# A third set of context scores in its own buffer, and a row scaling done by ScalarE in place of VectorE

**Profile.** How to read it: one execution, slowest core, us unless ns; L and a number is a source line. 1 busy time by engine, 2 the same in 40 slices (tenths; PEclk the granted TensorE clock), 3 DMA queues, 4 the chain that set the end, 5 groups by cost and what they waited for, 6 DMA issues and landing times.

```text
span 1065.5 us, 15352 instructions
## 1 busy us (share of the span) xinstructions
PE 787.9 (74%) x5375; PEld 547.5 (51%) x5378; DVE 663.7 (62%) x1758; ACT 379.8 (36%) x923; POOL 311.7 (29%) x375
## 2 busy tenths in 40 slices
PE   7898899988998397867897998988963443255570
PEld 4674455566887286744454554554531222154460
DVE  3554776656886553256687887988859875812221
ACT  2342234331222022114675676668823331011110
POOL 1401000012331054255134323341132221067762
PEclk9999999998999589879898999999966565568876
DMA  8400000000000559842000000000048002034446
GB/s 332 131 1 1 0 1 1 1 1 1 1 1 30 183 180 291 251 155 69 2 6 7 2 12 1 2 2 2 2 175 354 0 1 79 5 78 80 80 70 148
DMA packets 30856, 72.85 MB, mean 68 GB/s; under 512 B 6807, under 2 KB 17752, under 8 KB 29405
## 3 DMA queue, kind: packets, MB, share of 16 engines
q1 hardware_dynamic: 22332, 56.67, 15.0%
q0 software_dynamic: 8448, 15.21, 7.6%
HBM read 57.69 MB, written 14.17 MB: 67 GB/s over the span
## 4 chain that ended last, share of the span: by engine, by line
PE 44%; DVE 26%; issue 12%; POOL 6%; ACT 6%; DMA 5%; SPq 1%; DVEq 0%; POOLq 0%; ACTq 0%
DVE attn_region L2060 4%; PE psum L712 4%; PE psum L1384 4%; PE psum L1834 3%; PE psum L1877 2%; PE psum L743 2%; PE psum L1121 2%; PE psum L1860 2%; POOL scratch L1782 2%; DMA ffn_region<-in_f_experts_dram 2%; PE psum L1061 2%; PE psum L1393 2%; ACT attn_region L1988 1%; PE psum L362 1%; DMA l_sums<-ffn_region,scratch 1%
## 5 line engine op out<-in xcount | busy, mean ns | idle before, releaser
L1988 ACT ACTIVATE attn_region<-attn_region 128x256 f32<-128x256 f32 x256 | 126.8, 497 | 35.2 <-DVE attn_region L2065 35.0
L1877 PE MATMUL psum<-ident,attn_region 128*128 128x128 f32 x640 | 106.7, 291 | 19.3 <-DVE scratch L2078 12.0
L2060 DVE CUSTOM_DVE_ANT_0 attn_region<-psum,attn_region 128x256 f32<-128x256 f32 x256 | 93.0, 419 | 35.7 <-PE psum L1860 30.1
L1877 PEld LDWEIGHTS psum<-ident,attn_region 128*128 128x128 f32 x640 | 69.3, 144 | 72.6 <-issue 58.4
L1434 DVE SCALAR_TENSOR_TENSOR scratch<-scratch,psum 128x256 f32<-128x256 f32 x36 | 15.2, 421 | 130.9 <-ACT scratch L1421 130.9
L201 POOL TENSOR_TENSOR ln_rstd<-ln_mv,minus_half 128x2 f32<-128x2 f32 x20 | 14.3, 713 | 227.3 <-DVE ln_mv L185 227.2
L712 PE MATMUL psum<-ffn_region,xT 128*128 128x512 f32 x128 | 61.7, 620 | 0.0
L2078 DVE COPY scratch<-psum 128x512 f32<-128x512 f32 x80 | 55.0, 688 | 6.9 <-PE psum L1877 6.4
L1782 POOL TENSOR_TENSOR scratch<-attn_region 128x512 f32<-128x512 f32 x16 | 20.3, 1271 | 131.0 <-ACT attn_region L1991 129.8
L2787 POOL DMA_INDIRECT l_sums<-ffn_region,scratch x32 | 50.6, 1580 | 26.4 <-DVE ffn_region L2912 19.5
L1898 PE MATMUL psum<-scratch,attn_region 128*32 128x128 f32 x1024 | 55.1, 287 | 0.9 <-ACT scratch L2004 0.9
(11 more groups left out here) (389 smaller groups left out, 1853.0 us busy)
## 6 DMA issues: line engine op xcount, KB each, us to landing
ffn_region<-in_f_experts_dram SPq DMA_DIRECT2D x33, 384.0 KB, 5.5
attn_region<-in_f_experts_dram SPq DMA_DIRECT2D x4, 3072.0 KB, 20.4
l_expert_rows<-prob SPq DMA_DIRECT2D x16, 256.0 KB, 4.4
ffn_region<-in_f_w_dram SPq DMA_DIRECT2D x1, 2048.0 KB, 11.4
attn_region<-in_l_wo_dram SPq DMA_DIRECT2D x1, 2048.0 KB, 20.0
attn_region<-in_l_w_dram SPq DMA_DIRECT2D x1, 1536.0 KB, 6.9
ffn_region<-in_f_gate_dram SPq DMA_DIRECT2D x1, 1408.0 KB, 6.6
attn_region<-in_l_w_dram SPq DMA_DIRECT2D x4, 256.0 KB, 5.0
```

The lines of the kernel that those rows point to most:

```text
L1877: ins = pe.transpose(l2_pt_ps[n % 2][:, t * P:(t + 1) * P], l2_prob[:, u % 2, t, g * P:(g + 1) * P], ident[:, :])
L1988: ins = act.activation(ps, ps, ACT.Exp, bias=l2_neg[:, u % 2, r, g:g + 1], accum_out=l2_sum[:, j, h:h + 1])
L2060: st.mark(dve.tensor_tensor_reduce(out=l2_prob[:, u % 2, g, r * S:(r + 1) * S], in0=l2_sc[g][:, r * S:(r + 1) * S], in1=l2_mask[:, b % 2, ...
```

**Old kernel.**

| what | value |
|---|---|
| time, median of 3 runs | 1077.6 us (1076.48 to 1078.52) |
| the profiled execution's own time, and its span | 1067.29 us, 1065.5 us |
| mean granted TensorE clock | 0.865 of full speed |
| TensorE matmul busy | 787.9 us, 74% |
| VectorE busy | 663.7 us, 62% |
| ScalarE busy | 379.8 us, 36% |
| GpSimd busy | 311.7 us, 29% |

**Task.**

```python
# third attention: 32 heads of 8 channels, x layer-normalised first
scores = einsum(q, k) / sqrt(d) + attention_mask       # 256 keys of x
w = softmax(scores);            attn = w @ v
a_scores = einsum(q, a_k) / sqrt(d)                    # 64 keys of the context
attn += (tanh(gate) * softmax(a_scores)) @ a_v
x = x + tanh(g) * (attn @ Wo)

# quantised layer
def activation_quant(x):
    scale = 127.0 / clip(max(abs(x)), 1e-5)            # one factor a row
    return clip(round(x * scale), -128, 127) / scale
y = activation_quant(rms_norm(xn)) @ weight_quant(gate_w).T
h = silu(gate) * up                                    # 704 wide
out = activation_quant(rms_norm(h)) @ weight_quant(down_w).T
```

**Modification.** The scores of the context turn get a buffer of their own, l2_cprob, in place of a half of the alternating one. Group 1 of the four transposed groups of a turn is copied out of PSUM by ScalarE; VectorE keeps group 3. The layer norm of the batch after next and its transposition move to other turns. In the quantised layer VectorE ends with the row factors, and ScalarE multiplies by the factor and adds the rounding constant in an instruction of its own.

```diff
@@ -1675,6 +1675,7 @@
         l2_cmax = attn_region.take([P, 2, H2 // 2])
         l2_sum = attn_region.take([P, TB, H2])
         l2_csum = attn_region.take([P, TB, H2])
+        l2_cprob = attn_region.take([P, NQ, BANK])
 
         s_l2_load = sem("l2_load")
         s_mask = [sem(f"mask_loaded_{k}") for k in range(2)]
@@ -1775,7 +1776,7 @@
                     pool.wait_ge(s_exp, EXP0 + 2 * u + r + 1)
                     if u > SELF or r:
                         pool.wait_ge(s_csum, 2 * (TB * b + j) + r)
-                    part = l2_prob[:, u % 2, :, r * HQ * SK:(r + 1) * HQ * SK].rearrange("p g (h k) -> p g h k", k=SK)
+                    part = l2_cprob[:, :, r * HQ * SK:(r + 1) * HQ * SK].rearrange("p g (h k) -> p g h k", k=SK)
                     width = SK // 2
                     while width > 1:
                         half = l2_halves[:, :, :, 0:width]
@@ -1791,10 +1792,10 @@
                 if b + 1 < B:
                     clamp_mask(pool, b + 1)
                 context_sums(b, 0)
+                if b + 2 < B:
+                    ln_gpsimd(pool, b + 2 + 4 * B)
                 if b + 1 < B:
                     prepare(b + 1)
-                if b + 2 < B:
-                    ln_gpsimd(pool, b + 2 + 4 * B)
                 context_sums(b, 1)
 
         def l2_attn_tensor(pe, turns):
@@ -1865,16 +1866,21 @@
                                             l2_akdiag[rows, c, :, :].rearrange("p h k -> p (h k)"), start=True, stop=True)
                 ins.then_inc(s_score, 1)
 
+            def out_waited(n):
+
+                if n % NQ == NQ - 1:
+                    pe.wait_ge(s_pt_b, n // NQ + 1)
+                else:
+                    pe.wait_ge(s_pt, TURN0 + (NQ - 1) * (n // NQ) + n % NQ + 1)
+
             def turn_probs(u, g):
                 n = NQ * u + g
                 pe.wait_ge(s_exp, EXP0 + 2 * u + g // 2 + 1)
                 if n >= 2:
-                    if n % 2 == 0:
-                        pe.wait_ge(s_pt, TURN0 + n // 2)
-                    else:
-                        pe.wait_ge(s_pt_b, n // 2)
+                    out_waited(n - 2)
+                probs = l2_prob[:, u % 2, :, :] if u % TU < SELF else l2_cprob
                 for t in range(BANK // P):
-                    ins = pe.transpose(l2_pt_ps[n % 2][:, t * P:(t + 1) * P], l2_prob[:, u % 2, t, g * P:(g + 1) * P], ident[:, :])
+                    ins = pe.transpose(l2_pt_ps[n % 2][:, t * P:(t + 1) * P], probs[:, t, g * P:(g + 1) * P], ident[:, :])
                 ins.then_inc((s_ptT, s_ptT_b)[n % 2], 1)
 
             def weigh(n):
@@ -1882,10 +1888,7 @@
                     return
                 u, t = n // NQ, n % NQ
                 b, j, k = u // BU, u % BU // TU, u % TU
-                if n % 2 == 0:
-                    pe.wait_ge(s_pt, TURN0 + n // 2 + 1)
-                else:
-                    pe.wait_ge(s_pt_b, n // 2 + 1)
+                out_waited(n)
                 if k == 0 and t == 0:
                     pe.wait_ge(s_l2_v_out, b + 1)
                     pe.wait_ge(s_o, O0 + TB * b + j)
@@ -1927,6 +1930,7 @@
                 project(0, a)
             project_values(0)
             scores(0)
+            turn(1)
             for u in range(B * BU):
                 b, v = u // BU, u % BU
                 if u + 1 < B * BU:
@@ -1934,8 +1938,6 @@
                 for g in range(NQ):
                     turn_probs(u, g)
                     weigh(NQ * u + g - 2)
-                    if g == 1 and v == 0 and b + 1 < B:
-                        turn(b + 1)
                 if b and v == 1:
                     turn_sums(b - 1, 1)
                 if b and v == 2:
@@ -1952,6 +1954,8 @@
                     turn_sums(b, 0)
                 if v == 7:
                     result(b, 0)
+                if v == BU - 1 and b + 2 < B:
+                    turn(b + 2)
             for n in (NQ * B * BU - 2, NQ * B * BU - 1):
                 weigh(n)
             turn_sums(B - 1, 1)
@@ -1987,15 +1991,18 @@
                         ps = l2_prob[:, u % 2, g, r * S:(r + 1) * S]
                         ins = act.activation(ps, ps, ACT.Exp, bias=l2_neg[:, u % 2, r, g:g + 1], accum_out=l2_sum[:, j, h:h + 1])
                 else:
-                    ps = l2_prob[:, u % 2, :, r * HQ * SK:(r + 1) * HQ * SK]
+                    ps = l2_cprob[:, :, r * HQ * SK:(r + 1) * HQ * SK]
                     ins = act.activation(ps, ps, ACT.Exp)
                 ins.then_inc(s_exp, 1)
 
             def evac(n):
-                act.wait_ge(s_ptT, TURN0 + n // 2 + 1)
+                if n % 2 == 0:
+                    act.wait_ge(s_ptT, TURN0 + n // 2 + 1)
+                else:
+                    act.wait_ge(s_ptT_b, n // 2 + 1)
                 if n >= NQ:
                     act.wait_ge(s_pv, PV0 + n - NQ + 1)
-                act.activation(flat(l2_probT[:, n % NQ, :, :]), l2_pt_ps[0], ACT.Copy).then_inc(s_pt, 1)
+                act.activation(flat(l2_probT[:, n % NQ, :, :]), l2_pt_ps[n % 2], ACT.Copy).then_inc(s_pt, 1)
 
             def products_out(b, j):
                 act.wait_ge(s_pv, PV0 + NQ * TU * (TB * b + j + 1))
@@ -2005,6 +2012,7 @@
 
             turn_evac(act, turns, xT)
             values_out(0)
+            turn_evac(act, turns, xT)
             for r in range(2):
                 exps(0, r)
             for u in range(B * BU):
@@ -2014,16 +2022,17 @@
                     products_out(b - 1, 1)
                 if v == TU:
                     products_out(b, 0)
+                evac(NQ * u + 1)
                 if u + 1 < B * BU:
                     exps(u + 1, 0)
                 if b + 1 < B:
-                    if v == 0:
-                        turn_evac(act, turns, xT)
                     if v == BU - 1:
                         values_out(b + 1)
                 evac(NQ * u + 2)
                 if u + 1 < B * BU:
                     exps(u + 1, 1)
+                if v == BU - 1 and b + 2 < B:
+                    turn_evac(act, turns, xT)
                 if u == 1:
                     f2_weights_scalar(act)
             products_out(B - 1, 1)
@@ -2052,8 +2061,8 @@
                     if u >= 2:
                         dve.wait_ge(s_ptT, TURN0 + 2 * u - 2)
                         dve.wait_ge(s_ptT_b, 2 * u - 2)
-                    if u >= 2 and (u - 2) % TU == SELF:
-                        dve.wait_ge(s_csum, 2 * ((u - 2) // TU + 1))
+                    if u >= TU and k == SELF:
+                        dve.wait_ge(s_csum, 2 * (u // TU))
                 if k < SELF:
                     settle(dve)
                     for g in range(NQ):
@@ -2068,7 +2077,7 @@
                     ps = heads(psum[:, 1:1 + NQ, :])
                     top_of = l2_cmax[:, r, :].rearrange("p (g h) -> p g h", g=NQ)
                     st.done(dve.tensor_reduce(top_of, ps, AX, ALU.max))
-                    dve.tensor_tensor(heads(l2_prob[:, u % 2, :, :]), ps, top_of.unsqueeze(3).to_broadcast([P, NQ, HQ, SK]),
+                    dve.tensor_tensor(heads(l2_cprob), ps, top_of.unsqueeze(3).to_broadcast([P, NQ, HQ, SK]),
                                       ALU.subtract).then_inc(s_shift, 1)
 
             def evac(n):
@@ -2127,9 +2136,9 @@
                 if v == TU:
                     inverse_sums(b, 0)
                 if b + 2 < B:
-                    if v == BU - 2:
+                    if v == TU:
                         ln_moments(dve, st, b + 2)
-                    if v == BU - 1:
+                    if v == TU + 2:
                         dve.wait_ge(s_ln_rstd, 4 * B + b + 3)
                         ln_apply(dve, b + 2, b + 2 + 25)
                 if (b, v) in weight_steps:
@@ -2155,7 +2164,6 @@
                 b, v = u // BU, u % BU
                 if u + 1 < B * BU:
                     shift(u + 1, 0)
-                evac(NQ * u + 1)
                 middle(b, v)
                 if u + 1 < B * BU:
                     shift(u + 1, 1)
@@ -2239,6 +2247,8 @@
         s_row_ss = sem("hidden_squares_summed")
         s_row_rms = sem("hidden_rms_ready")
         s_hn = sem("hidden_times_norm")
+        s_x_factor = sem("row_rounding_factor_ready")
+        s_h_factor = sem("hidden_factor_ready")
         s_h_scaled = sem("hidden_scaled_and_rounded")
         s_hq = sem("hidden_quantised")
         s_l3_load = sem("l3_load")
@@ -2467,8 +2477,11 @@
             act.activation(flat(l3_summary), bank(1, 2), ACT.Copy).then_inc(s_l3_sum_out, 1)
 
             def whole_rows(b):
-                act.wait_ge(s_x_scaled, b + 1)
+                act.wait_ge(s_x_factor, b + 1)
                 act.wait_ge(s_turned, turns.now())
+                for j in range(TB):
+                    act.activation(f2_xs[:, j, :], f2_xs[:, j, :], ACT.Copy, scale=row_q[:, j:j + 1], bias=ROUND).then_inc(s_x_scaled, 1)
+                act.wait_ge(s_x_scaled, TB * b + TB)
                 act.activation(flat(f2_xq), flat(f2_xs), ACT.Copy, bias=-ROUND).then_inc(s_xq, 1)
 
```

(10 more changed lines are left out.)

**Estimate beforehand.** The prediction took the third attention to be bound by a loop with no engine saturated, the quantised layer by VectorE. 1077.6 - 15 (third attention) - 7 (quantised layer) = 1055.6 us, range 1044 to 1070 us.

**After the run.** Change in run time: -2.5%.

| | before | after |
|---|---|---|
| time, median of 4 runs | 1078.06 us (1076.48 to 1079.88) | 1051.98 us (1049.07 to 1053.0) |
| ratio to before, 95% interval | | 0.9753 [0.9728, 0.9778] |
| span of the profiled execution | 1065.5 us | 1048.6 us |
| mean granted TensorE clock | 0.865 | 0.860 |

The account below looks back on a forecast made before the run.

Parts of the forecast that it names:

- A turn is a loop through VectorE: Third attention: next scores wait for VectorE's two passes; taking the copy out was part of 15 us, 0.4 for each of 40 turns.
- The turn from which the loop was read: Third attention, last batch, without projections: scores follow scores after 6.28 us, with 1.76 us between VectorE's two passes.
- VectorE's wait for GpSimd's sums is 3.4 us: Third attention: 3.4 us of VectorE waiting, ended by the own buffer, among some 26 us that can come back.
- ScalarE has the room for 40 more copies of 0.58 us: Third attention: ScalarE takes 23 us of copies in a 284 us stretch with 33.0 + 24.5 + 21.8 us idle.
- The feared way to a slower kernel: Third attention: exponentials held behind a copy, 0.15 us more a turn, quantised layer no faster: 1083.6 us; chance of slower 0.06.
- The quantised layer gains 9.3 us of VectorE's time less 2.3 us of waits: 7 us: Quantised layer: sixteen scalings leave VectorE, 9.3 us; 2.3 us given back at start, end and tanh waits; 7 us gained.
- one row of 4.2 us: Quantised layer: VectorE's idle time before its costliest group, taken to show that VectorE is hardly idle and bounds the layer.

**Why the prediction was right, and where it was not.**

The time came out at 1051.98 us for a forecast of 1055.6: 26.1 us gained where 22 were forecast. The main cause of the outcome is the third attention's 21.4 us (276.7 to 255.3 us), of which 10.9 to 12.6 us are the copy of one of four transposed groups that VectorE no longer makes between its two passes over the scores, and some 10 us are two stalls at batch ends that moving the layer norm ends. About 4 of these 10 us are TensorE at the lower level of its granted clock during the stalls. The quantised layer adds 4.5 us.

- *A turn is a loop through VectorE, and the copy of group 1 sits in it: the copy's removal gives most of 15 us.* The mechanism held; its size was forecast a little too high. With only the copy moved the third attention took 265.8 us, 10.9 us less than before; with only the copy put back it took 267.9, 12.6 us more than after; and an unrelated addition of 0.68 us at its place gave 14.2 us back. Per turn that is 0.27 to 0.32 us, not 0.4, out of a copy of 0.69 us, since TensorE's own work is nearly as long as the loop: in the last batch the chain after runs through TensorE alone, 5.90 us a turn. The turn from which the loop was read was also a special one. Of the 1.76 us between VectorE's two passes there the copy held 0.60 us, and 1.06 us were the scaling of a tile's output, which a plain turn does not have; in a plain turn of the same batch the second pass started 0.61 us behind the copy's start (753.62 and 754.23 us). A loop is read from several turns.
- *VectorE's wait for GpSimd's sums is 3.4 us, and the own buffer ends it.* This is the step that failed. The loss at the two batch ends was about 10 us: with only the copy moved, the two stretches of five turns that cross them took 74.4 us, and 64.7 with everything. The sizing counted one engine's idle row. The stall began further up, with GpSimd standing 6.56 us before an inverse root that VectorE delivered late, and its cost also lay in busy time: the two normalisations took 2.01 us beside GpSimd's sums and 0.73 us alone. It went on to TensorE, whose granted clock fell after it had stood idle: with only the copy moved, the first projection of the next batch and the scores behind it took 5.60 and 4.69 us at the two batch ends, where they take 3.13 us at full clock, 4.0 of the 9.7 us. The forecast has no term for the clock. And the buffer was not needed: with the scores back in the shared buffer and the norm moved, the two stretches still took 64.7 us; with the own buffer and the norm at its old place, 68.8. The forecast had spoken of the norm's move nowhere. Either part alone gains, the norm's move all of it. Of the last 4.1 us, 1.6 are the clock; what share of the other 2.5 is the slow normalisation and what is TensorE's later transposition was not separated. That the stall makes the clock fall is not proved either: at the first batch end it fell in all three kernels with the norm there, but also in one of the five with the norm moved, at a cost of 1.6 us; at the second it fell only with the norm at the end and the buffer shared.
- *ScalarE has the room for 40 more copies of 0.58 us.* Right. It stands idle 20.4 us before 120 copies where it stood 21.9 before 80, and 5.8 us before its exponentials where it stood 33.0. The feared way to a slower kernel, exponentials held behind a copy, did not appear.
- *The quantised layer gains 9.3 us of VectorE's time less 2.3 us of waits: 7 us.* The term that came off VectorE was right, 9.03 us (88.74 to 79.71 us busy). That VectorE is hardly idle in this layer was misread from one row of 4.2 us: it was idle 24.96 of 113.70 us. What is given back was sized too small, 4.5 us in place of 2.3. VectorE's waits for the tanh (4.1 to 6.3 us), for the down projection (4.5 to 6.3 us) and for the inverse root (0.4 to 1.3 us) took it. A likely reason, argued from the order of the lists and not tested: ScalarE's scaling of 704 elements takes 0.88 us where VectorE's took 0.59, stands ahead of ScalarE's other work in order, and lengthens the path to TensorE's transposes. With the scaling put back alone the layer took 113.7 us, as before.

So the sum was near partly by luck, as errors cancelled: the third attention was forecast 6.4 us too low (15 for 21.4), since the batch ends brought some 10 us where 3.4 us of waiting had been counted, while the copy brought less than the 15 us that were forecast for the stage; and the quantised layer was 2.5 us too high (7 for 4.5).

The Trainium skill, Perfetto Trace Analysis, section "Optimizing Scalar/DVE Operations", says that work may be given to the scalar engine when DVE is saturated. This trace adds a case to it: VectorE was busy 225.5 of the 276.7 us of the third attention and not saturated, and the move still gained, because VectorE's place in the loop counted, not its share.

**What to carry to other kernels.**

Size a stall by the stretch that it lengthens, not by the idle row of the engine that waits last: cut the stage at a recurring instruction, compare the pieces, and the odd ones show the place. Read the granted clock of each piece beside its length: here it explained 1.6 us between two traces of the same attention code, and about 4 of the 10 us at the batch ends. When an in-order engine serves two others, ask what stands ahead of the urgent work in its list; moving that work to an earlier turn brought more here than a second buffer did. Between two passes that free a buffer for TensorE, any instruction costs, even one nobody waits for; and taken off, it brings less than its length once TensorE's own work becomes the limit.

**What the runs showed of the hardware.**

VectorE's normalisation (128 x 256, float32, SBUF to SBUF) took 0.40 us alone and 0.89 to 1.20 us each beside GpSimd's sums at the first batch end of before. GpSimd was held in its turn by another VectorE instruction, the scaling of 128 x 2816 weights (1.61 us): a halving took 1.93 us beside it and 0.46 us without, which made the group of four 3.47 us where it took 1.98, and an addition of 128 x 16 elements took 1.63 us after, where it took 0.21 before.

In both cases GpSimd's instruction began within 0.05 us of VectorE's and ended 0.08 us (the addition) or 0.32 us (the halving) behind its end, so it looks as if it stood still until VectorE was done. The Trainium skill, SBUF — State Buffer, section "SBUF: two separate sides", says that VectorE's two-port instructions and GpSimd take a shared pair of SBUF ports as an exclusive lock, held for a whole instruction. The traces agree with it in these places; no run here was made to test it.

TensorE's projection of 8 matmuls (128 x 256) took 1.99 us at a granted clock of 1.00 and 3.78 us at 0.51, and 8 matmuls of scores 1.14 and 2.09 us.

The time up to the first feed-forward matmul, in which the first weights are loaded, lay between 92.6 and 104.0 us in eight profiles of kernels that are alike there. A difference of a few microseconds between two spans says little before it is cut by stage.
